# Causal mask joined with the row maximum on VectorE, in place of mask matmuls, in both attentions of a four-layer stack

**Profiler page.** The page is one execution under the profiler, slowest core; times in us unless marked ns, Lnnn a source line. Parts: engine busy times, 40 slices in busy tenths (PEclk is TensorE's granted clock), DMA queues, the critical chain, the costliest instruction groups (busy, mean ns, idle before and its releaser), DMA issues.

```text
span 389.3 us, 6974 instructions; the slowest of 8 cores (385.8 to 389.3 us)
## 1 busy us (share of the span) xinstructions
PE 333.6 (86%) x2310; PEld 277.9 (71%) x2310; DVE 320.0 (82%) x806; ACT 219.0 (56%) x474; POOL 160.7 (41%) x149
## 2 busy tenths in 40 slices
PE   0408876899988999886799999999999999988996
PEld 0106544778788999755688888888888888775885
DVE  3797986676766836988989999999999999957786
ACT  2426887678526333354456766666677557662752
POOL 5379504025503200334525455554444525440444
PEclk9999996899999999998899999999999999999999
DMA  5799300000000000055425122332331222000001
GB/s 156 283 330 324 83 2 1 2 2 0 3 2 1 2 0 2 2 169 157 103 88 158 32 54 56 109 85 78 95 79 47 54 56 55 1 3 1 0 2 54
DMA packets 12115, 26.55 MB, mean 68 GB/s; under 512 B 2472, under 2 KB 3888, under 8 KB 11952
## 3 DMA queue, kind: packets, MB, share of 16 engines
q1 hardware_dynamic: 12080, 26.11, 22.8%
HBM read 17.71 MB, written 0.52 MB: 47 GB/s over the span
## 4 chain that ended last, share of the span: by engine, by line
PE 62%; DVE 25%; ACT 5%; issue 5%; DMA 1%; DVEq 0%; ACTq 0%
PE bank L1522 9%; PE bank L1590 8%; PE bank L1620 8%; PE bank L1561 6%; PE bank L1640 6%; PE bank L1607 5%; PE bank L1113 4%; DVE a_nmax L678 3%; PE bank L1959 3%; PE bank L1938 3%; PE bank L1141 3%; DVE c_probs L1456 2%; DMA xres<-x 1%; ACT a_pT L693 1%; DVE b_hid L969 1%
## 5 line engine op out<-in xcount | busy, mean ns | idle before, releaser
L1312 POOL TENSOR_TENSOR c_turn<-c_raw,cosT 128x512 f32<-128x512 f32 (+2 forms) x34 | 42.3, 1244 | 94.7 <-ACT c_raw L1343 92.7
L1270 POOL TENSOR_TENSOR c_w_lo<-c_w_raw,c_high 128x512 fp32r<-128x512 f32 x32 | 47.2, 1482 | 22.7 <-ACT c_high L1264 22.7
L1456 DVE TENSOR_SCALAR c_probs<-c_probs,c_rsum 128x128 f32<-128x128 f32 (+1 forms) x64 | 51.0, 819 | 0.0
L1343 ACT ACTIVATE c_raw<-bank,c_bias 128x512 f32<-128x512 f32 (+2 forms) x34 | 22.5, 663 | 43.5 <-PE bank L1522 43.5
L1620 PE MATMUL bank<-c_pT,c_v 128*128 128x512 f32 (+2 forms) x192 | 45.0, 346 | 0.2 <-DVE c_zT L1467 0.2
L1590 PE MATMUL bank<-c_qkT 128*128 128x128 f32 (+3 forms) x128 | 43.5, 448 | 2.0 <-DVE c_qkT L1431 1.5
L1522 PE MATMUL bank<-c_xT,c_high 128*128 128x512 f32 (+2 forms) x144 | 42.0, 376 | 0.4 <-issue 0.4
L607 ACT ACTIVATE a_probs<-bank,a_nmax 128x128 f16<-128x128 f32 (+1 forms) x64 | 32.0, 527 | 14.9 <-DVE a_nmax L678 13.4
L1360 ACT ACTIVATE c_probs<-bank,c_nmax 128x128 f32<-128x128 f32 (+1 forms) x64 | 33.5, 528 | 11.9 <-DVE c_nmax L1444 10.4
L1113 PE MATMUL bank<-b_gu_hi,b_xT 128*128 128x352 f32 x128 | 36.3, 342 | 2.1 <-DVE b_hid L969 1.8
L1607 PE MATMUL bank<-ident,c_probs 128*128 128x128 f32 x160 | 28.9, 280 | 6.0 <-DVE c_probs L1456 5.1
(11 more groups left out here) (239 smaller groups left out, 897.3 us busy)
## 6 DMA issues: line engine op xcount, KB each, us to landing
c_cross<-c_raw SPq DMA_DIRECT2D x60, 128.0 KB, 2.3
c_w_raw<-in_c SPq DMA_DIRECT2D x1, 4096.0 KB, 29.8
c_w_raw<-in_c SPq DMA_DIRECT2D x4, 1024.0 KB, 5.6
b_gu_raw<-in_b SPq DMA_DIRECT2D x2, 1408.0 KB, 12.3
b_dn_raw<-in_b SPq DMA_DIRECT2D x1, 1664.0 KB, 18.3
d_up_raw<-in_d SPq DMA_DIRECT2D x4, 256.0 KB, 2.9
d_dn_raw<-in_d SPq DMA_DIRECT2D x4, 256.0 KB, 2.8
xres<-x SPq DMA_DIRECT2D x1, 512.0 KB, 5.6
```

Of the source, the lines that this page charges most:

```text
L1270: pool.tensor_tensor(head_low(h)[:, cols], head_raw(h)[:, cols], head_high(h)[:, cols].bitcast(F32), ALU.subtract).then_inc(w_lo, 1)
L1312: pool.tensor_tensor(turn[:, j, cols], raw[:, h % 2, j, cols], cosT[:, cols], ALU.mult).then_inc((first_cos if first else qk_cos)[j], 1)
L1456: dve.tensor_scalar(pr, pr, c_rsum[:, h % 2, i:i + 1], None, ALU.mult).then_inc(c_probs_ready[i], 1)
```

**Timings so far.**

- time, median of 3 runs: 391.47 us (391.18 to 391.88)
- span of the profiled execution: 389.3 us on the slowest core (385.8 to 389.3 us)
- TensorE matmul busy: 333.6 us, 86%, 2310 instructions
- VectorE busy: 320.0 us, 82%, 806 instructions
- ScalarE busy: 219.0 us, 56%, 474 instructions
- GpSimd busy: 160.7 us, 41%, 149 instructions
- chain that ended last: PE 62%, DVE 25%, ACT 5%, issue 5%, DMA 1%
- mean granted TensorE clock: 0.960 to 0.982 of full, by core

**Reference program.**

```python
# layer 0: q, k RMS-normalized and rotated, f16
logits = jnp.einsum('btgrh,bsgh->bgrts', qg, k, preferred_element_type=jnp.float32) * head_scale
causal = pos[:, None] >= pos[None, :]
logits = jnp.where(causal[None, None, None, :, :], logits, jnp.finfo(jnp.float32).min)
probs = jax.nn.softmax(logits, axis=-1).astype(jnp.float16)
out = jnp.einsum('bgrts,bsgh->btgrh', probs, v)

# layer 1: Q, K with bias, rotated, f32
scores = jnp.einsum('bqnd,bknd->bnqk', Q, K) / math.sqrt(d_head)
scores = jnp.where(causal[None, None], scores, -jnp.inf)
probs = jax.nn.softmax(scores, axis=-1)
z = jnp.einsum('bnqk,bknd->bqnd', probs, V)

x = x + _L0_attn_ref(_layernorm(x, axis=-1), ...)
x = x + _L0_ffn_ref(_layernorm(x, axis=-1), ...)
x = x + _L1_attn_ref(_layernorm(x, axis=-1), ...)
x = x + _L1_ffn_ref(_layernorm(x, axis=-1), ...)
```

**Modification.** The mask becomes +1e38 and is held as a 128x512 bf16 tile, zero but for its last 128 columns. The scores are computed negated (the sign goes into the scale of q), the mask matmuls are gone, and one VectorE instruction adds the mask to the bank in place and keeps the minimum of each row. ScalarE's exponential gets a scale of -1.

```diff
-MASKED = -1e38
+MASKED = 1e38
+HIGHEST = 3e38
...
 def make_causal(pool, chain, m):
     chain.step(pool.memset(m, 0.0))
     chain.done()
-    chain.step(pool.affine_select(out=m, in_=m, compare_op=ALU.is_ge, fill=MASKED, base=0,
+    last = m[:, S - P:S]
+    chain.step(pool.affine_select(out=last, in_=last, compare_op=ALU.is_ge, fill=MASKED, base=0,
                                   pattern=[[-1, P]], channel_multiplier=1))
+
+def masked_minimum(dve, scores, causal, least):
+    n = scores.shape[1]
+    return dve.tensor_tensor_reduce(out=scores, in0=scores, in1=causal[:, S - n:S], scale=1.0, scalar=HIGHEST,
+                                    op0=ALU.add, op1=ALU.min, accum_out=least)
...
-    ident_b = keep("ident_b", [P, P], BF16)
-    causal = keep("causal", [P, P], BF16)
+    causal = keep("causal", [P, S], BF16)
...
-        make_identity(pool, chain, ident_b[:])
...
-                               a_ps_s(n, k)[:, 0:TRI[2 * u + k]], ACT.Exp,
+                               a_ps_s(n, k)[:, 0:TRI[2 * u + k]], ACT.Exp, scale=-1.0,
...
-            by = float(HD0) ** -1 if j == 0 else 1.0
+            by = -float(HD0) ** -1 if j == 0 else 1.0
...
-                dve.tensor_reduce(a_nmax[:, n % 2, k:k + 1], a_ps_s(n, k)[:, 0:TRI[2 * u + k]], AX.X, ALU.max,
-                                  negate=True).then_inc(a_max_ready, 1)
+                if n == 0 and k == 0:
+                    dve.wait_ge(masks_made, 1)
+                masked_minimum(dve, a_ps_s(n, k)[:, 0:TRI[2 * u + k]], causal,
+                               a_nmax[:, n % 2, k:k + 1]).then_inc(a_max_ready, 1)
...
                 pe.matmul(a_ps_s(n, k)[:, 0:TRI[i]], qT[:, r, i * P:(i + 1) * P], kT[:, g, 0:TRI[i]],
-                          start=True, stop=False)
-                pe.matmul(a_ps_s(n, k)[:, i * P:TRI[i]], ident_b[:], causal[:],
-                          start=False, stop=True).then_inc(a_scores_ps, 1)
+                          start=True, stop=True).then_inc(a_scores_ps, 1)
...
-                               scale=SCALE1 if j == 1 else 1.0).then_inc((first_raw if first else qk_raw)[j], 1)
+                               scale=-SCALE1 if j == 1 else 1.0).then_inc((first_raw if first else qk_raw)[j], 1)
...
-                act.activation(c_probs[:, h % 2, P_AT[i]:P_AT[i + 1]], c_ps_s[i % 2][:, 0:TRI[i]], ACT.Exp,
+                act.activation(c_probs[:, h % 2, P_AT[i]:P_AT[i + 1]], c_ps_s[i % 2][:, 0:TRI[i]], ACT.Exp, scale=-1.0,
...
-                dve.tensor_reduce(c_nmax[:, h % 2, i:i + 1], c_ps_s[i % 2][:, 0:TRI[i]], AX.X, ALU.max,
-                                  negate=True).then_inc(c_max_ready[i], 1)
+                masked_minimum(dve, c_ps_s[i % 2][:, 0:TRI[i]], causal, c_nmax[:, h % 2, i:i + 1]).then_inc(c_max_ready[i], 1)
...
-        chain.step(dve.tensor_scalar(c_bias[:, 0, :], c_bias[:, 0, :], SCALE1, None, ALU.mult))
+        chain.step(dve.tensor_scalar(c_bias[:, 0, :], c_bias[:, 0, :], -SCALE1, None, ALU.mult))
...
             pe.matmul(c_ps_s[i % 2][:, 0:TRI[i]], qkT[:, h % 2, 1, i * P:(i + 1) * P],
-                      qkT[:, h % 2, 0, 0:TRI[i]], start=True, stop=False)
-            pe.matmul(c_ps_s[i % 2][:, i * P:TRI[i]], ident_b[:], causal[:], start=False,
-                      stop=True).then_inc(c_scores_ps[i], 1)
+                      qkT[:, h % 2, 0, 0:TRI[i]], start=True, stop=True).then_inc(c_scores_ps[i], 1)
```

More of the change, by code:

```diff
@@ L276, in preln_stack @@
     TOP = nc.sbuf_top // 32 * 32
-    AT_RAW1 = BASE + 16256
+    AT_RAW1 = BASE + 16256 + 512
     AT_HIGH1 = AT_RAW1 + RAW_FIRST * HW1 * 4
@@ L388, in preln_stack @@
     k_pad = sb("a_k_pad", [P, NT, G0, GW], F16)
+    bo16 = sb("a_bo16", [P, D], F16)
     sb = Arena(nc, AT_LOOP, TOP)
     wo16 = sb("a_wo16", [P, NC, D], F16)
-    bo16 = sb("a_bo16", [P, D], F16)
     qkv = sb("a_qkv", [P, NT, QKV0], F16)
```

**Forecast.** TensorE was taken to bound the second attention, a chain of waits alternating between VectorE and TensorE the first. Terms -3.8 - 1.9 + 4.0 = -1.7 us, kept as -1.3 us, gave 390.2 us, range 386 to 398 us.

**Effect.** The edit hardly moved the run time (+0.26%).

The changed kernel takes 392.85 us (median of 20 runs) against 391.53 us: fast runs to fast runs a ratio of 1.0026 (95% interval 1.0015 to 1.0038), that is 1.0 us slower. The forecast was 390.2 us and faster; the time lies in the range, but on the other side.

The account below looks back on a forecast made before the run.

Parts of the forecast that it names:

- TensorE bounds the second attention; its 64 mask matmuls come off the path: Second attention: TensorE busy 30.00 of 30 us, all 64 mask matmuls on the path at 0.06 us, 3.8 us less.
- VectorE's added work, 0.32 us a head, goes into its stalls there: Second attention: four joined instructions a head, 0.08 us more each, are taken up by VectorE's stalls.
- The stall named: Second attention: VectorE's normalization of 384 columns holds about 0.8 us of stall, twice a head, which can shrink.
- The accumulator read is a second small instruction: Each joined instruction: handing out the minimum priced as one more tiny instruction, 150 ns, half probably overlapped, so 0.08 us.
- its 4.0 us in the first attention: First attention: some 50 of the 64 maxima lie on the path, so handing out the minimum adds 4.0 us.
- The mask matmuls taken from the first attention give 1.9 us back: First attention: about one of a unit's two mask matmuls is on the path, 32 x 0.06 = 1.9 us less.
- The rival named, VectorE as the new bound of the second attention with a time near 397 us: Both attentions: joined instruction costs 0.15 us more each, VectorE bounds the second, about 397 us; slower overall given 0.42.
- The rival's own terms: 9.6 us more less 1.9 us in the first attention; in the second, about as much as the masks saved back.
- held at -1.3: Whole kernel: the sum of -1.7 us kept as -1.3 us, since VectorE will not absorb everything.

Follow-up runs that it names:

- the halves: Joined instruction in one attention only, TensorE adding the mask in the other, against the kernel before: second alone 389.83 us (0.9947), first alone 394.73 us (1.0079).
- the warming matmuls: Changed kernel plus 40 useless 512-column matmuls on TensorE while it waits for the rotated q and k: 393.45 us, ratio to before 1.0036.

**Why the prediction was wrong.**

The kernel became 1.0 us slower (ratio 1.0026, 1.0015 to 1.0038), where 1.3 us less was forecast. Main cause: without its mask matmuls TensorE stays at 1.2 GHz for about 13 us longer in the first attention (until 51.8 us on the mean of the cores, where it was 39.2 us), and loses more there than the matmuls took. The proof is that the changed kernel got faster by about 1.5 us (ratio to before 0.9987, 0.9974 to 1.0000) when 32 useless 128-column matmuls, whose result the scores overwrite, were put into the first 16 units; the low stretch of the clock then ended at 39.4 us.

**TensorE bounds the second attention; its 64 mask matmuls come off the path: right, but 3.8 us was too much.** A head's period (the distance from one head to the next) went from 11.21 to 11.04 us, and the stage from 170.1 to 167.4 us. With the joined instruction there alone the kernel took 389.83 us, 2.1 us less than before (ratio 0.9947, 0.9926 to 0.9968). A matmul of 128 columns is worth 0.055 us on the path, close to the 0.06 us forecast: with useless ones in the masks' places a head took 11.26 us, 0.22 us more than without. The difference is VectorE's: 0.05 us a head came back.

**VectorE's added work, 0.32 us a head, goes into its stalls there: wrong in size, and the absorbing was not borne out.** From start to start the four joined instructions hold VectorE for 1.68 us a head, the four maxima 1.60 us: 0.08 us more. With TensorE's work as before (the useless matmuls in place), 0.05 us of it lengthened the head. The stall named, in the normalization of 384 columns, kept its length (1452 and 1454 ns). The products with the sines went from 1030 to 1052 ns down to 1017 ns at equal work of TensorE, and to 942 ns in the changed kernel, where the head is shorter; why they stall was not tested.

**The accumulator read is a second small instruction: right; its 4.0 us in the first attention: too much.** It is recorded with 139 to 142 ns. Where the chain of waits goes through it, it adds 0.06 to 0.07 us, against 0.08 us forecast, but VectorE's next instruction mostly starts together with it, and the chain of the slowest core goes through 24 reads in the first attention, not 50. With TensorE given as many matmuls as before, so that its clock rose at the same time, the first attention took 64.0 us against 62.8 us: about 1.3 us for everything that VectorE does more. A round of two units in the chain has four reads, and grew only from 1.79 to 1.86 us.

**The mask matmuls taken from the first attention give 1.9 us back: the step that failed, with the wrong sign.** With useless matmuls in their places that attention took 64.0 us, and without any 65.0 to 65.9 us (two kernels with the same first attention as the changed one had 65.0 and 65.7): 0.9 to 1.9 us lost instead of 1.9 won. The forecast took 0.06 us a matmul from a chain at 2.4 GHz and held everything else fixed. It also counted one such matmul a unit, where the chain has one in a round of two units: 13 mask matmuls with 1.1 us in all lay on the chain of the slowest core in that attention. What it missed stood in the kernel before already: there the transposes took 314 ns in the first units and 219 ns from 35 to 41 us on. The work that brings the clock up was in those units, and the mask matmuls were part of it. After the change one core's row reads 0.50 from 31 to 46 us and 1.00 only from 51 us on, where before it read 1.00 from 36 us on. At the low clock a round of two units took 2.07 us, and 1.86 us with the clock up and the same work of VectorE. The Trainium skill puts it so ("TensorE: Matmul & The Clock Gate", section "Part 1: The HAM clock gate (the "warmup" mystery)"): the clock is set by how busy TensorE has been recently. The runs agree in that 32 matmuls more moved the rise from 51.8 to 39.4 us.

**The rival named, VectorE as the new bound of the second attention with a time near 397 us: not so.** Its busy time rose to 29.94 of 30 us, but each 128-column matmul of TensorE still adds its 0.055 us to the period, as the 11.26 us show. The rival's own terms, 9.6 less 1.9 us in the first attention and nothing gained in the second, come to 399.2 us, outside the range given, and not to 397 us.

In sum: forecast -3.8 in the second attention and +2.1 in the first, held at -1.3; measured by the halves -2.1 and +3.1 (ratio 1.0079, 1.0058 to 1.0099, for the first alone), in all +1.0 us. That the time came within 3 us of the forecast is luck: in the first attention a cost of VectorE that was 2.7 us too high stood in for a loss at the low clock that was not forecast. The joined instruction in the second attention alone is the version to keep.

What stays open: the price of the low clock is known no closer than 0.9 to 1.9 us of the first attention. 0.8 us of it is in the units 9 to 16, which took 8.29 us at the low clock and 7.51 us with the useless matmuls. The difference of 0.9 us between kernels with the same first attention goes with the clock's next low stretch, which begins at 62 to 66 us: with the joined instruction in the first attention alone, the six cores where it lasted 7 us took 64.5 to 64.8 us, the two where it lasted 10 us 66.2 and 66.4 us. What decides between the two was not tested.

**What to carry to other kernels.**

Ask of each matmul that a change removes at which clock TensorE runs in that stretch and what brought the clock there: in a stretch bound by TensorE at 2.4 GHz it gives back its columns, in a stretch bound by waits shortly after an idle one its removal can cost more than it took. Compare the duration of an untouched instruction (here the transposes, 219 or 314 ns) before and after; it shows such a change of the clock at once. And where a change is applied to two stages with different bounds, forecast and time them apart.

**What the runs showed of the hardware.**

- TensorE's clock stayed at the lower level in stretches in which the engine was recorded as busy for most of the time: in one core of the changed kernel for 4.38 of 5 us, with 41 matmuls, at a granted clock of 0.50 (36 to 41 us), and the clock came up only at 50 us. Before the change the same core had 3.71 of 5 us, with 57 matmuls, at 1.00 in that stretch. A high recorded busy share did not mean that the clock would rise.
- 40 matmuls of 512 columns ahead of the first attention brought the clock up, but TensorE then waited for q and k (3.54 us in one core), and the clock was down again before the first scores in all 8 cores (30.3 us, first scores at 30.6 us, in that core).
- The read of the accumulator behind a VectorE instruction is recorded with 139 to 142 ns, and in about 800 of the changed kernel's 1024 reads on 8 cores the next VectorE instruction started at the same instant.
- In single cores a head of the second attention, or the stretch between the attentions, is longer by 1.5 us (12.7 against 11.2 us; 75.4 against 73.9 us), in the kernel before too. Each time the clock falls to the lower level there, for about 3 us at the head or about 7 us between the attentions. Their number differs from kernel to kernel (2 of 8 cores between the attentions before, 8 of 8 with the warming matmuls); what decides it was not tested.
